# The experts' part of the last layer: sorted tiles for three of four sequences in place of all experts for all

### What does this kernel compute?

```
mod = silu(c) @ w_adaln + b_adaln
...
x = x + g_msa[:, None, :] * o
xf = modulate(ln(x), sh_mlp, sc_mlp).reshape(-1, 288)
topk_logits, topk_idx = top_k(xf @ w_gate, 2)
gates = softmax(topk_logits)
cw = sum(one_hot(topk_idx, 4) * gates[..., None], axis=1)
hmid = gelu(einsum('tc,ech->eth', xf, w1) + b1[:, None, :])
eo = einsum('eth,ehc->etc', hmid, w2) + b2[:, None, :]
return x + g_mlp[:, None, :] * einsum('te,etc->tc', cw, eo)
```

### Which lines change?

The last layer has 13 windows. The first sequence still goes through all four experts (windows 0 to 2 and 12). The tokens of the other three are sorted: their modulated rows, followed by 64 columns of repeats to make each row 352 wide, are scattered to a DRAM table that has a region for each expert, each row twice, by indirect DMAs of GpSimd; the table is zeroed at the start of the program. The rows are then read back as 9 tiles of 512 rows, each of one expert (windows 3 to 11); 3072 rows fill six tiles, and up to three more are partly filled. A tile is turned by 12 transposes on TensorE (`lng`), goes through a window, and is stored to DRAM. In the last window indirect DMAs gather each token's two results, and `merge` weighs and adds them. Ranks within an expert, the tile table and the slots are computed on VectorE in windows 0 to 2. Weights come anew for every window, at an address read from the table, in three raw buffers instead of two. From the second window's weights on, VectorE makes the remainders instead of GpSimd.

```diff
+LAST, SEL = LAYERS - 1, B - 1
+GROUPED = 2 * SEL + EXPERTS[-1] - 1
+FRONT = 3
+WINDOWS = (B, B, GROUPED + EXPERTS[-1])
+WBASE = [sum(WINDOWS[:l]) for l in range(LAYERS + 1)]
+REGION = SEL * N
+XROWS = (EXPERTS[-1] + 1) * REGION
...
-for _e in range(1, EXPERTS[-1]):
-    PIECES += [("w1", LAYERS - 1, _e, c) for c in range(3)] + [("w2", LAYERS - 1, _e, c) for c in range(3)]
+for _v in range(1, WINDOWS[-1]):
+    PIECES += [("w1", LAST, _v, c) for c in range(3)] + [("w2", LAST, _v, c) for c in range(3)]
...
+def tile_of(v):
+    return v - FRONT if FRONT <= v < FRONT + GROUPED else None
+def expert_of(v):
+    return v if v < FRONT else v - GROUPED
...
+def grouped_window(l, v):
     out = [(4, "fin", l, v - 1, 0)] if v > 0 else []
+    i = v - FRONT
+    if v > 0 and tile_of(v - 1) is not None:
+        out += [(5, "store", l, i - 1, 0)]
     if v == 0:
...
+        out += leaving(l) + [(4, "modrow", l, 1, 0), (12, "mod", l, 1, 0)]
+        out += [(14, "gate", l, 0, 0), (15, "gturn", l, 0, 0), (16, "gexp", l, 0, 0), (18, "weigh", l, 0, 0)]
+        out += [(16, "gate", l, 1, 0), (18, "gturn", l, 1, 0), (20, "gexp", l, 1, 0), (21, "rank", l, 1, 0), (23, "weigh", l, 1, 0)]
+        out += [(22, "scatter", l, 1, 0)]
+    if v == 1:
+        out += [(t // 2, "stats2", l, 2, t) for t in range(TT)] + [(2, "mean2", l, 2, 0), (0, "modrow", l, 2, 0)]
+        out += [(8 + c, "ln2", l, 2, c) for c in range(3)] + [(8, "mod", l, 2, 0)]
+        out += [(11, "gate", l, 2, 0), (13, "gturn", l, 2, 0), (15, "gexp", l, 2, 0), (16, "rank", l, 2, 0), (18, "weigh", l, 2, 0)]
+        out += [(17, "scatter", l, 2, 0)]
+        out += [(9 + t // 2, "stats2", l, 3, t) for t in range(TT)] + [(11, "mean2", l, 3, 0), (11, "modrow", l, 3, 0)]
+        out += [(15 + c, "ln2", l, 3, c) for c in range(3)] + [(17, "mod", l, 3, 0)]
+    if v == 2:
+        out += [(0, "gate", l, 3, 0), (2, "gturn", l, 3, 0), (4, "gexp", l, 3, 0), (5, "rank", l, 3, 0), (7, "weigh", l, 3, 0)]
+        out += [(6, "scatter", l, 3, 0), (6, "table", l, 0, 0), (10, "slots", l, 0, 0)]
+    if v + 1 < WINDOWS[l]:
+        first = PIECE["w1", l, v + 1, 0]
+        loads = {0: (-2, -2, 4, 6, 9, 11), 1: (0, 1, 2, 8, 10, 12), 2: (-3, -2, -1, 8, 10, 11)}.get(v, (-3, -2, -1, 8, 10, 12))
+        out += [(t, "load", l, first + q, 0) for q, t in enumerate(loads)]
+        out += [(t, "split", l, first + q, 0) for q, t in enumerate((5, 7, 9, 12, 14, 16) if v > 0 else (1, 3, 7, 9, 12, 15))]
+        out += [(9 if v > 0 else 16, "side", l, v + 1, 0)]
+    if i == -1:
+        out += [(12, "xg", l, 0, 0)] + [(15 + c, "lng", l, 0, c) for c in range(3)]
+    if 0 <= i < GROUPED - 1:
+        out += [(1, "xg", l, i + 1, 0)] + [(11 + 2 * c, "lng", l, i + 1, c) for c in range(3)]
+    if v == WINDOWS[l] - 1:
+        out += [(6, "gather", l, j, 0) for j in range(SEL)]
+        out += [(t, "merge", l, j, part) for j, t in ((0, 16), (1, 20), (2, 21)) for part in range(2)]
         out += [(21, "fin", l, v, 0)]
     return out
...
+            sp.dma_start(tok_rows.rearrange("(k p) c -> p k c", p=128),
+                         act32[:, 0, 0:CW].unsqueeze(1).broadcast_to([128, XROWS // 128, CW])).then_inc(zero_out, 16)
             for l in range(LAYERS):
...
+            def tile_load(l, v):
+                sp.wait_ge(xs_out, ALL_XS)
+                if v >= 2:
+                    sp.wait_ge(misc_full, MISC["lng", l, v - 2, 2] + 1)
+                row = 0
+                if v > 0:
+                    sp.wait_ge(table_ready, 1)
+                    row = sp.value_load(tab[0:1, 1, v - 1:v], min_val=0, max_val=XROWS - N)
+                sp.dma_start(XG[v % 2][:, :, :], tok_rows[bass.ds(row, N), :].rearrange("(t p) c -> p t c", p=128)).then_inc(xg_in[v % 2], 16)
...
+            def tile_store(l, v):
+                sp.wait_ge(acc_free, TT * (WBASE[l] + FRONT + v + 1))
+                sp.dma_start(exp_rows[N * v:N * v + N, :].rearrange("(t p) c -> p t c", p=128), rowt[:, :, :]).then_inc(ys_out, 16)
...
                 elif kind == "split":
-                    low_weights(i)
+                    if i < PIECE["w1", LAST, 1, 0]:
+                        low_weights(i)
+                elif kind == "setup":
...
+                elif kind == "scatter":
+                    pool.wait_ge(zero_out, 16)
+                    pool.wait_ge(mod_done, i)
+                    pool.wait_ge(idx_ready, i)
+                    for t in range(TT):
+                        for r in range(2):
+                            pool.indirect_dma_start(tok_rows, bass.IndirectOffsetOnAxis(idx[:, i - 1, t, r:r + 1], 0),
+                                                    XG[(i - 1) % 2][:, t, :], None).then_inc(xs_out, 16)
+                    pool.wait_ge(xs_out, 16 * 2 * TT * i)
+                elif kind == "gather":
+                    if i == 0:
+                        pool.wait_ge(ys_out, 16 * GROUPED)
+                        pool.wait_ge(slots_ready, 1)
+                        pool.wait_ge(misc_full, MISC["lng", l, GROUPED - 1, 2] + 1)
...
+                        for r in range(2):
+                            pool.indirect_dma_start(GA[i][r][:, t, :], None, exp_rows,
+                                                    bass.IndirectOffsetOnAxis(yidx[:, i, t, r:r + 1], 0)).then_inc(yg_in[i], 16)
...
+            def merge(j, part):
+                first, second = GA[j]
+                if part == 0:
+                    dve.wait_ge(yg_in[j], 16 * 2 * TT)
+                    for t in range(TT):
+                        dve.tensor_scalar(first[:, t, :], first[:, t, :], cws[:, j, t, 0:1], None, ALU.mult).then_inc(dve_done, 1)
+                        step()
+                    dve.wait_ge(dve_done, steps[0])
+                    for t in range(TT):
+                        dve.scalar_tensor_tensor(out=first[:, t, :], in0=second[:, t, :], scalar=cws[:, j, t, 1:2],
+                                                 in1=first[:, t, :], op0=ALU.mult, op1=ALU.add).then_inc(dve_done, 1)
+                        step()
+                    return
+                xb = X[:, TT * (j + 1):TT * (j + 2), :]
+                dve.wait_ge(dve_done, steps[0])
+                dve.wait_ge(mlp_in, mlp_in_total(LAST))
+                dve.tensor_tensor(first, first, bc3(gbc[:, j + 1, :], TT), ALU.mult).then_inc(dve_done, 1)
+                dve.wait_ge(dve_done, step())
+                dve.tensor_tensor(xb, xb, first, ALU.add).then_inc(merged, 1)
+                dve.wait_ge(merged, j + 1)
...
+                elif kind == "split":
+                    if i >= PIECE["w1", LAST, 1, 0]:
+                        hi, lo, rows, low, src = weights(i)
+                        dve.wait_ge(raw_lo, i)
+                        dve.wait_ge(raw_hi, i + 1)
+                        high = hi if low.start == 0 else hi[64:low.stop]
+                        dve.tensor_tensor(lo, src[low], high.bitcast(F32), ALU.subtract).then_inc(raw_lo, 1)
...
+                if kind == "lng":
+                    pe.wait_ge(xg_in[i % 2], 16 * (i // 2 + 1))
+                    rows = 128 if k < 2 else 96
+                    for t in range(TT):
+                        ins = pe.transpose(bank[0:rows, 128 * t:128 * t + 128], XG[i % 2][:, t, 128 * k:128 * k + rows], ident[:, :])
```

More of the change, by code:

```diff
@@ L10 @@
 F32R = mybir.dt.float32r
+U32 = mybir.dt.uint32
 ALU = mybir.AluOpType
@@ L39 @@
 EARLY = 2
-EBASE = [sum(EXPERTS[:l]) for l in range(LAYERS + 1)]
+LAST, SEL = LAYERS - 1, B - 1
[5 more added lines that the diff above has]
+XROWS = (EXPERTS[-1] + 1) * REGION
+CW = C + 64
+FAR = 65536.0
 PLACED = 16 * 8
-CONSTS = 31
+CONSTS = 32
 LEAD = 3
@@ L59, in ticks @@
         starts_m.append(len(seq))
-        tiles = EXPERTS[l] * B * FT
+        tiles = WINDOWS[l] * FT
         seq += [("m", l, n, half) for n in range(tiles + 2) for half in range(2)]
@@ L238, in items @@
             out += [(AT[l] + 32 * b + t, *key) for t, *key in attention_window(l, b)]
-        for v in range(B * EXPERTS[l]):
-            rows = dense_window(l, v) if EXPERTS[l] == 1 else expert_window(l, v)
+        for v in range(WINDOWS[l]):
+            rows = dense_window(l, v) if l < LAST else grouped_window(l, v)
             out += [(MT[l] + 2 * FT * v + t, *key) for t, *key in rows]
@@ L361, in build @@
         HMq = at(o_qk + 16384, "HMq", [128, 5, N], F32R)
-        HMw = at(o_qk + 43776, "HMw", [128, 5, N], F32R)
+        XG = [at(o_qk + 43776 + 5632 * z, f"XG{z}", [128, TT, CW]) for z in range(2)]
+        modr = at(o_qk + 43776 + 11264, "modr", [128, 2, CW])
+        GA = [[XG[r][:, :, 0:C] for r in range(2)]]
+        GA += [[at(o + 4608 * r, f"GA{o}{r}", [128, TT, C])[:, :, :] for r in range(2)] for o in (o_qk, o_qk + 23040)]
         def hq(b):
@@ L400, in build @@
         squares = rest("squares", [128, C])
+        o_qvar = here[0]
         qvar = rest("qvar", [128, 2, TT, H])
+        o_qroot = here[0]
         qroot = rest("qroot", [128, 2, TT, H])
@@ L417, in build @@
```

(159 more changed lines are left out.)

309 lines of the change are left out of this document (222 added, 87 removed).

### Where does the old version spend its time?

How to read it: one execution, slowest core, us unless ns; L and a number is a source line. 1 busy time by engine, 2 the same in 40 slices (tenths; PEclk the granted TensorE clock), 3 DMA queues, 4 the chain that set the end, 5 groups by cost and what they waited for, 6 DMA issues and landing times.

```text
span 1894.1 us, 27931 instructions
## 1 busy us (share of the span) xinstructions
PE 1738.4 (92%) x9838; PEld 1141.3 (60%) x9838; DVE 1159.2 (61%) x2573; ACT 914.4 (48%) x1635; POOL 577.1 (30%) x567
## 2 busy tenths in 40 slices
PE   6775899998998889998899999999999999999998
PEld 2443444433796634443378764444388899999997
DVE  7863677773555667677436567777445645455454
ACT  2323476667354468675745247676733322222221
POOL 4432122214555323332435232222523301101000
PEclk9997699999999889899899999998999899999999
DMA  7202333331001222323100223333110000100000
GB/s 245 79 2 71 95 105 91 91 112 48 11 1 51 91 82 72 90 70 114 57 11 1 88 67 109 92 100 114 39 38 19 20 25 20 44 10 29 1 26 25
DMA packets 65866, 116.49 MB, mean 61 GB/s; under 512 B 9443, under 2 KB 25235, under 8 KB 65439
## 3 DMA queue, kind: packets, MB, share of 16 engines
q1 hardware_dynamic: 65728, 114.71, 19.6%
HBM read 83.46 MB, written 30.73 MB: 60 GB/s over the span
## 4 chain that ended last, share of the span: by engine, by line
PE 70%; DVE 10%; ACT 7%; issue 4%; DMA 4%; POOL 4%; SPq 2%; DVEq 0%; ACTq 0%; POOLq 0%
PE ps L1696 25%; PE ps L1780 15%; PE ps L1749 8%; PE ps L1735 7%; PE ps L1844 6%; PE ps L1717 5%; ACT Pr L1545 2%; DMA heads_t<-stage 2%; PE ps L1820 1%; DVE negmax L1133 1%; ACT HQ L1520 1%; DVE GT L1059 1%; ACT act L1519 1%; ACT xn L1441 1%; PE ps L1586 1%
## 5 line engine op out<-in xcount | busy, mean ns | idle before, releaser
L1133 DVE TENSOR_REDUCE negmax<-ps 128x1 f32<-128x512 f32 x768 | 488.3, 681 | 221.3 <-PE ps L1717 218.0
L1545 ACT ACTIVATE Pr<-ps 128x512 f32<-128x512 f32 x768 | 410.6, 602 | 208.3 <-PE ps L1735 208.0
L1556 ACT ACTIVATE g<-ps,b1col 128x512 f32<-128x512 f32 x216 | 148.2, 688 | 449.1 <-PE ps L1696 445.0
L1322 DVE CAST G<-g 128x512 fp32r<-128x512 f32 x216 | 122.8, 568 | 280.7 <-ACT g L1556 280.2
L1735 PE MATMUL ps<-QK 55*128 55x512 f32 x768 | 239.5, 515 | 33.4 <-ACT Pr L1545 25.2
L1780 PE MATMUL ps<-W2a,G 128*128 128x288 f32 x1728 | 263.4, 302 | 4.8 <-DVE rowt L1143 4.8
L1780 PEld LDWEIGHTS ps<-W2a,G 128*128 128x128 f32 x1728 | 247.9, 192 | 19.1 <-DVE G L1324 7.3
L1749 PE MATMUL ps<-Pr,V 128*32 128x512 f32 x1536 | 220.0, 646 | 0.0
L1717 PE MATMUL ps<-QK 54*128 54x512 f32 x768 | 196.6, 444 | 18.7 <-DVE negmax L1133 7.0
L1735 PEld LDWEIGHTS ps<-QK 55*128 55x128 f32 x768 | 92.2, 192 | 198.7 <-ACT Pr L1545 103.5
L1324 DVE TENSOR_TENSOR G<-g,G 128x512 fp32r<-128x512 f32 x216 | 170.4, 789 | 7.4
(11 more groups left out here) (221 smaller groups left out, 2241.1 us busy)
## 6 DMA issues: line engine op xcount, KB each, us to landing
QK<-heads_t SPq DMA_DIRECT2D x192, 144.0 KB
heads_t<-stage SPq DMA_DIRECT2D x96, 252.0 KB
QK<-heads_t SPq DMA_DIRECT2D x192, 72.0 KB
raw<-in_w SPq DMA_DIRECT2D x18, 432.0 KB
raw<-in_w SPq DMA_DIRECT2D x12, 576.0 KB
WA<-in_ada_w SPq DMA_DIRECT2D x3, 1728.0 KB
heads_t<-stage SPq DMA_DIRECT2D x24, 144.0 KB
QK<-W1a SPq DMA_DIRECT2D x192, 2.0 KB
```

What stands on the lines that cost most here:

```text
L1133: dve.tensor_reduce(negmax[:, m % 2, h, t:t + 1], ps[:, row_bank(l, s, i), :], AX, ALU.max, negate=True).then_inc(a_free, 1)
L1322: dve.tensor_copy(G[:, n % 3, 0, :], g32[:, n % 2, :]).then_inc(g_hi, 1)
L1545: act.activation(Pr[:, t % 2, 2 * half + pair, :], ps[:, (16 * s + u) % 3, :], ACT.Exp, scale=SCALE).then_inc(b_free, 1)
L1556: act.activation(g32[:, n % 2, :], ps[:, hidden_bank(s), :], ACT.Gelu if l == 1 else ACT.Gelu_apprx_tanh, bias=b1col[:, e, s % FT:s % FT + ...
```

### How long did it take before?

| what | value |
|---|---|
| time, median of 3 runs (range) | 1899.22 us (1898.35 to 1902.36) |
| profiled execution: its time, its span | 1896.54 us, 1894.1 us |
| TensorE busy | 1738.4 us, 92% of the span |
| VectorE busy | 1159.2 us, 61% |
| ScalarE busy | 914.4 us, 48% |
| GpSimd busy | 577.1 us, 30% |
| moved by DMA | 116.49 MB, 61 GB/s in the mean |

### Did it help?

The edit hardly moved the run time (-0.4%).

The kernel after took 1894.78 us (median of 20 runs, 1878.30 to 1903.30), the kernel before 1899.79 us (median of 20 runs, 1891.97 to 1917.02). The ratio is 0.996 with a 95% interval of 0.9941 to 0.9979. That is some 8 us faster by the ratio and 5 us by the medians, where 36 us were forecast, and 1894.78 us lies outside the range of 1834 to 1892 us. The profiled execution of the kernel after took 1903.30 us, the longest of the 20.

A forecast was written before the change was run, and what follows sets the result against it. TensorE was taken to bound the kernel where the change acts. The terms 17 + 15 + 3 + 14 - 88 gave -39 us, about -36 us after 3 us of border stalls: 1862 us, range 1834 to 1892 us.

The forecast's parts named there:

- Three windows fewer, -88 us: Last layer's experts' part: 16 windows of about 29.3 us on TensorE become 13, removing 88 us, all on the path.
- -88 + 17 + 3: Windows behind the front: three windows fewer (-88 us), transposes (+17 us) and stalls at borders of windows (about 3 us).
- the 3 us for borders of windows: Experts' part: some stalls at borders of windows, about 3 us, added to a sum of -39 us.
- Transposes, +17 us: Nine sorted tiles: 108 transposes at 0.156 us each add 17 us on TensorE.
- Weights made anew for every window on VectorE, free: Sorted windows: casts, subtractions and remainders, 20 us of VectorE work, fit in 31 us as spare work.
- The front, +15 us of stall and +3 us of clock: Before the first sorted window: 15 us of stall, plus perhaps 3 us because gaps may keep TensorE's clock low.
- the 0.83 that the forecast took: TensorE's clock before the first sorted window, taken as already 0.83 of full speed; gaps may keep it low, perhaps 3 us.
- the 18 us forecast: The front: 15 us of stall before the first sorted window and perhaps 3 us of low TensorE clock.
- The last window, no cost: Last window: the sum held no term for gathers running beside the other engines, 0 us.
- its way to end slower: 24 scatters and 24 gathers cost GpSimd 3 us each, weights' loads 4 us per tile: about 1920 us; slower's chance 0.07.
- Merges at the end, +14 us: End of the kernel: three merges of about 6.8 us before the last finish, two not hidden, 14 us.

### Why was the prediction wrong?

**The main cause.** Sorting removed what it was to remove, but GpSimd's indirect copies, at both ends of the sorted tiles, took back 28 to 30 us, most of the 36 us forecast. In the front (the first three windows) the scatters stood in GpSimd's order ahead of remainders that TensorE waited for: with those remainders made by VectorE the kernel took 1872.51 us instead of 1894.78. In the last window the gathers held up ScalarE and TensorE: with 8 of the 24 gathers the kernel took 1875.53 us. With both edits it took 1865.11 us, 29.7 us less. That this is 3 us from the forecast is in part luck: the kernel with both edits leaves out 16 of the gathers, and misses of opposite sign in the forecast's terms cancel in it.

**Three windows fewer, -88 us: right.** The 13 windows behind the front took 389.9 us before; their 10 successors need 305.2 us when the gathers begin only after the last matmul. That is 84.7 us less, 17 us more than the forecast's -88 + 17 + 3. Some 8 us of the 17 are the fourth window of before, which had taken 37.6 us, not 29, with a gate and a low clock of its own; its gate now stands in the front. The rest are transposes that came cheaper and the 3 us for borders of windows, which TensorE, full throughout the sorted tiles, does not show.

**Transposes, +17 us: the size was off.** The forecast took the busy time of one, 0.156 us, and by busy time it was near: 56 of them were busy for 8.4 us in the sorted tiles, 0.15 us each at clock 1.00. But the next matmuls start before the last transpose has ended, so that four add 0.44 us to the chain and not 0.6. That is 1.3 us for a tile, about 11 us for the eight tiles whose transposes stand inside another tile's window.

**Weights made anew for every window on VectorE, free: right.** VectorE was busy 18.4 of 30 us in the sorted tiles, and TensorE 271.96 of 272.00 us at clock 1.00. Making the remainders on VectorE cost nothing there.

**The front, +15 us of stall and +3 us of clock: wrong, and the first step that failed.** The first three windows grew by 42.4 us, of which some 8, by the lengths of the windows, had been part of the fourth window of before. The estimate added up VectorE's work and looked for the wait at the border of the first sorted tile. It did not follow GpSimd's order. There, eight indirect copies took 13.3 us and another 3.81 us to land, ahead of the remainders of the next sequence's rows, and 11.5 and 1.62 us the next time. The gate matmuls that need those remainders left TensorE idle for 8.74 and 12.95 us, after which it ran at the lower clock level. The clock was misread too: the 0.83 that the forecast took was granted from 1500 to 1530 us, in the fourth window of before, while the first three windows of before had 0.91 to 0.94, and the kernel after fell to 0.72 and 0.77 from 1470 to 1530 us. With the remainders on VectorE the front shrank by 15 us, to 146.8. The other 27 us above before were not taken apart. Less the 8 us of the fourth window they are near the 18 us forecast, but no run shows what they are made of: VectorE, busy 27.26 of 30 us from 1440 to 1470 us, ends TensorE's two waits once GpSimd does not, and no run priced it alone.

**The last window, no cost: wrong, the second step that failed.** The forecast named a price for scatters and gathers only in its way to end slower, 3 us of GpSimd each, and put the gathers' hold on the other engines at nothing, without a reason. A gather cost GpSimd 0.95 to 1.25 us, one of the 24 1.95 us, and all fitted into the time of a window; but the window took 49.1 us. Begun after the last matmul, the same gathers left it at 32.5 us; replaced by plain copies of the same bytes, at 36.4 us. So 12.7 us are the hold-up by the indirect copies. About 4 us more are the first merge, which stands ahead of a step's split in VectorE's order: TensorE waits 2.45 us for it and takes 3.1 us instead of 1.8 for the twelve matmuls behind.

**Merges at the end, +14 us: right.** From the last matmul to the end it took 19.8 us instead of 7.1.

**What stays open.** In all, the experts' part is 13 us shorter by the traces, where 36 us were forecast: the front and the last window cost 24 and 17 us more than their terms, and the windows between gave 17 us more. By the ratio the kernel is 8 us faster (4 to 11). The profiled execution of the kernel after came to the experts 20.6 us later than that of before; up to 130 us the two run alike to 0.1 us, and later stretches differ by when the clock was granted (seven matmuls near 163 us took 1.89 us before and 3.35 us after). The experiments' traces, whose kernels are the same up to there as the kernel after, entered the part between 1379.5 and 1398.4 us. With a single trace of before, it can't be said whether the change costs a few microseconds there.

### What carries over to other kernels?

Before giving an engine a burst of slow work, list what stands behind it in that engine's order and who waits for that: a burst of eight indirect copies, and the wait for them to land, delayed three subtractions of 1.4 us, and those stopped TensorE. An engine with idle time on average is not free at a given moment, and a gap costs more than its length when the clock falls behind it (seven matmuls took 3.15 us behind each gap, 1.8 us otherwise). Do not count a long run of indirect copies beside another engine as free because it fits: price it by one run that begins it later, as was done here with the 24 gathers.

### What did the runs show of the hardware?

Indirect gathers of 128 rows through GpSimd cost the issuing engine 0.95 to 1.25 us each in the kernel after (one 1.95 us). While 24 of them ran, from 1845 to 1877 us, ScalarE twice started a gelu 5 and 10 us after its matmuls had ended by the profile, though VectorE had finished the split before it. TensorE, too, paused for 1.02 and 0.44 us among the matmuls of a step whose operands were ready. Its last pause, 5.45 us, ends behind the split of the late gelu:

```profile
1855.36 1.79 PE L2131 MATMUL ps<-HQ,W1a 128*128 128x512 f32 x7
...
1862.32 0.69 ACT L1991 ACTIVATE g<-ps,b1col 128x512 f32<-128x512 f32 x1 [7.67 <-remote]
...
1863.06 3.35 PE L2131 MATMUL ps<-HQ,W1a 128*128 128x512 f32 x7 [4.28 <-ACT g L1991]
...
1866.21 4.31 PE L2216 MATMUL ps<-W2a,G 128*128 128x288 f32 x20
...
1871.54 0.29 PE L2216 MATMUL ps<-W2a,G 128*128 128x288 f32 x1 [1.02 <-issue]
...
1872.27 0.82 PE L2216 MATMUL ps<-W2a,G 128*128 128x288 f32 x3 [0.44 <-issue]
...
1876.57 0.69 ACT L1991 ACTIVATE g<-ps,b1col 128x512 f32<-128x512 f32 x1 [13.56 <-remote]
...
1878.55 3.25 PE L2216 MATMUL ps<-W2a,G 128*128 128x288 f32 x12 [5.45 <-issue]
```

It was no single event: with the remainders on VectorE the two waits of ScalarE were 5.36 and 16.91 us, here 7.67 and 13.56. But not every gather does it. Beside the first eight, from 1845 to 1855 us, TensorE's steps began 3.22 to 3.26 us apart, its full pace, as they did in the run with those eight alone. Plain copies of the same bytes at 223 GB/s did nothing of the kind, and neither did the scatters: beside the first of them, TensorE's steps began 3.22 us apart (1454.87 and 1458.09 us). What the gathers and the other engines share is not shown, nor what sets the hold-up off. A late fetch of instructions is not what the trace shows: in the 32 us of the gathers its instruction queues moved one packet, at 0.3% of the DMA engines' time and 17 us into the window, and with the gathers begun after the last matmul they moved one in the window too, at the same point.
